# A feed-forward kernel with conditional input: new order of the lists of ScalarE and VectorE in the pairs multiplied plainly, another rotation of the double banks

**Profiler page.** How to read it: one execution, slowest core, us unless ns; L and a number is a source line. 1 busy time by engine, 2 the same in 40 slices (tenths; PEclk the granted TensorE clock), 3 DMA queues, 4 the chain that set the end, 5 groups by cost and what they waited for, 6 DMA issues and landing times.

```text
span 251.7 us, 2921 instructions
## 1 busy us (share of the span) xinstructions
PE 240.6 (96%) x1102; PEld 199.9 (79%) x1102; DVE 173.9 (69%) x208; ACT 133.9 (53%) x184; POOL 1.2 (0%) x5
## 2 busy tenths in 40 slices
PE   8989999999974899999999999999999999999994
PEld 8988888887853678888888888888888888888883
DVE  4899789659858358969999998686971635423053
ACT  5299988965995756977547544190242331313000
POOL 1000000000000000000000000000000000000000
PEclk9999999999998999999999999999999999999999
DMA  6999800466796330562472022020031380000044
GB/s 195 408 410 404 295 0 20 152 247 253 255 309 272 102 148 20 233 249 62 189 252 57 30 85 86 0 83 0 19 97 53 104 313 3 0 0 0 0 165 171
DMA packets 12190, 36.11 MB, mean 143 GB/s; under 512 B 1296, under 2 KB 1808, under 8 KB 12176
## 3 DMA queue, kind: packets, MB, share of 16 engines
q1 hardware_dynamic: 12176, 35.92, 40.0%
HBM read 33.82 MB, written 2.10 MB: 143 GB/s over the span
## 4 chain that ended last, share of the span: by engine, by line
PE 73%; ACT 9%; DVE 9%; DMA 5%; issue 3%; SPq 0%; DVEq 0%; ACTq 0%
PE psum L449 12%; PE psum L453 12%; PE psum L451 12%; PE psum L544 10%; PE psum L543 10%; PE psum L545 10%; DMA ring<-in_m 4%; DVE scratch L1071 2%; PE psum L382 2%; PE psum L384 1%; PE psum L383 1%; ACT ring L673 1%; ACT sign L669 1%; ACT y_high L617 1%; PE psum L410 1%
## 5 line engine op out<-in xcount | busy, mean ns | idle before, releaser
L543 PE MATMUL psum<-w_high,y_high 128*128 128x512 f32 x112 | 43.6, 389 | 0.0
L544 PE MATMUL psum<-w_low,y_high 128*128 128x512 f32 x112 | 43.6, 389 | 0.0
L545 PE MATMUL psum<-w_high,y_low 128*128 128x512 f32 x112 | 43.6, 389 | 0.0
L1040 DVE TENSOR_TENSOR y_low<-hidden,y_high 128x1024 fp32r<-128x1024 f32 x14 | 17.0, 1222 | 25.5 <-ACT y_high L739 25.3
L739 ACT CAST y_high<-hidden 128x1024 fp32r<-128x1024 f32 x14 | 14.7, 1054 | 35.0 <-PE psum L545 35.0
L449 PE MATMUL psum<-y_high,w_high 128*128 128x512 f32 x80 | 31.8, 397 | 0.0
L451 PE MATMUL psum<-y_low,w_high 128*128 128x512 f32 x80 | 31.4, 393 | 0.0
L453 PE MATMUL psum<-y_high,w_low 128*128 128x512 f32 x80 | 31.4, 392 | 0.0
L449 PE MATMUL psum<-y_high,plain_w_high 128*128 128x512 f32 x60 | 23.9, 398 | 6.0 <-ACT hidden L703 4.7
L967 DVE SCALAR_TENSOR_TENSOR ring<-sign,coeff,ring 128x1024 f32<-128x1024 fp8e4 x19 | 24.3, 1278 | 1.1 <-ACT sign L656 1.1
L545 PEld LDWEIGHTS psum<-w_high,y_low 128*128 128x128 f32 x112 | 21.0, 188 | 4.4
(11 more groups left out here) (99 smaller groups left out, 400.2 us busy)
## 6 DMA issues: line engine op xcount, KB each, us to landing
ring<-in_m SPq DMA_DIRECT2D x34, 512.0 KB, 4.8
ring<-in_w SPq DMA_DIRECT2D x9, 512.0 KB, 4.5
hidden<-in_w SPq DMA_DIRECT2D x6, 512.0 KB, 13.1
scratch<-in_w SPq DMA_DIRECT2D x5, 512.0 KB, 4.5
hidden<-in_x SPq DMA_DIRECT2D x2, 1024.0 KB, 7.1
scratch<-in_x SPq DMA_DIRECT2D x1, 2048.0 KB, 9.8
out<-scratch SPq DMA_DIRECT2D x8, 256.0 KB, 2.0
hidden<-in_cond_w SPq DMA_DIRECT2D x1, 256.0 KB, 2.7
```

The source lines that it names most:

```text
L543: nc.tensor.matmul(dst, h_high, w_high[:, w_set, m], start=start, stop=False)
L544: nc.tensor.matmul(dst, h_high, w_low[:, w_set, m], start=False, stop=False)
L545: return nc.tensor.matmul(dst, h_low, w_high[:, w_set, m], start=False, stop=stop)
L1040: nc.vector.tensor_tensor(h_part(y_low, u), hidden_of(u).rearrange("p (h t) -> p h t", h=2), h_part(y_high, u).bitcast(F32), ALU.subtract)\
```

**Timings so far.**

| before | |
|---|---|
| median of 3 runs | 253.83 us |
| the profiled execution's own time | 253.43 us |
| its span | 251.7 us |
| TensorE busy | 240.6 us (96%) |
| VectorE busy | 173.9 us (69%) |
| ScalarE busy | 133.9 us (53%) |
| VectorE, 128x1024 tensor_tensor (L937, L930, L997) | 1.22 us |
| VectorE, 128x1024 scalar_tensor_tensor (L967) | 1.28 us |
| VectorE, c12 and c22 (L1007, L1014), 128x512 | 0.69 us |
| VectorE, the three of sums (L980, L984, L986) | 0.69, 0.42, 0.42 us |
| ScalarE, 128x1024 sign (L669), abs (L673), silu (L703) | 1.06, 1.05, 1.00 us |

**Reference program.**

```python
def _binary_diff_weight(w, base):
    d = w - base
    coeff = jnp.mean(jnp.abs(d))
    return base + coeff * jnp.sign(d)
y = jnp.einsum('bct,bcd->bdt', x, W[condition])
gate = jnp.einsum('bsh,ih->bsi', y, W1)
up = jnp.einsum('bsh,ih->bsi', y, W3)
out = x + jnp.einsum('bsi,hi->bsh', jax.nn.silu(gate) * up, W2)
```

**Patch.** Nothing is computed otherwise. The list of ScalarE and that of VectorE have another order from about pair 1 to pair 5. The double banks go round as 0, 4, 2 in place of 0, 2, 4; for the pairs 5 and 6 (i = 1, 2), p1 now waits for five and six emptied banks in place of six and six. The comparison of staged pair 6 goes into the step of pair 5, each up to 8 into the step after, and that of 9 is a second one in the step of pair 7. `t_high` of T4 stands ahead of the loop and waits for the last plain matmul itself.

```diff
--- before.py
+++ after.py
@@ -57,7 +57,7 @@
     BLOCKS = 14
-    ABSORBED = ({5: 7, 6: 8, 7: 9, 8: 10, 9: 11, 10: 12, 11: 13}, {})
+    ABSORBED = ({5: 6, 6: 7, 7: 8, 8: 10, 9: 11, 10: 12, 11: 13}, {7: 9})
     W1_CHUNKS = [(u * UNIT, PAIR) for u in range(0, TILES - 2, 2)] + [
         ((TILES - 2) * UNIT, UNIT),
@@ -125,7 +125,7 @@
         BASE_BANKS = [0, 4]
         SIGN_BANKS = [2, 0]
-        AB_BANKS = [0, 2, 4]
+        AB_BANKS = [0, 4, 2]
         C_BANKS = [6, 7]
         LAST = [AB_BANKS[(len(SEVEN) - 1 - i) % 3] for i in range(3)]
         LAST_C = [C_BANKS[(len(SEVEN) - 1 - i) % 2] for i in range(2)]
@@ -466,7 +466,7 @@
                 if i == 0:
                     pe.wait_ge(early_gate_ready, 2)
                 elif i < 3:
-                    pe.wait_ge(classic_drained, 2 * len(CLASSIC))
+                    pe.wait_ge(classic_drained, 2 * len(CLASSIC) + i - 2)
                 elif i - 3 < GATE_SEVEN:
                     pe.wait_ge(gate_drained, i - 2)
                 else:
@@ -628,6 +628,8 @@
             def t_high(i, first):
                 act.wait_ge(t_added, i + 1)
+                if first == B12:
+                    act.wait_ge(classic_summed, 4 * len(CLASSIC))
                 nc.scalar.copy(y_high[:, first:first + 2, :], t_full(i)).then_inc(t_high_ready, 1)
             def early_high(u):
@@ -791,10 +793,10 @@
             w1_signs(2)
             early_silu(0)
             plain_high(2)
-            abs_of_diff(0)
             t_high(0, T1)
             classic_silu(1, 0)
             w1_signs(3)
+            abs_of_diff(0)
             early_silu(1)
             t_high(1, T2)
             plain_high(3)
@@ -807,37 +809,36 @@
             abs_of_diff(1)
             plain_high(4)
             classic_silu(2, 0)
+            w1_signs(5)
             sums_high(4)
             signs(2)
-            abs_of_diff(2)
             act.wait_ge(t_low_ready, 1)
             classic_silu(2, 1)
-            w1_signs(5)
+            abs_of_diff(2)
+            fork(4)
+            plain_high(5)
+            w1_signs(6)
             signs(3)
             abs_of_diff(3)
-            fork(4)
-            plain_high(5)
+            keep_p5(4)
             signs(4)
-            abs_of_diff(4)
-            keep_p5(4)
-            w1_signs(6)
-            signs(5)
-            abs_of_diff(5)
             act.wait_ge(t_low_ready, 2)
             act.wait_ge(t_added, 4)
             classic_silu(3, 0)
+            abs_of_diff(4)
             sums_high(5)
             keep_u2(4)
-            signs(6)
-            abs_of_diff(6)
+            t_high(3, T4)
+            signs(5)
             first, second = ABSORBED
             for q in SEVEN[1:]:
                 if q == SEVEN[1]:
                     act.wait_ge(t_low_ready, 3)
                     classic_silu(3, 1)
+                    abs_of_diff(5)
                 elif q - 2 < PAIRS:
                     silu_straight(q - 2)
                 fork(q)
@@ -847,8 +848,6 @@
                 keep_p5(q)
                 if q + 1 in SEVEN:
                     sums_high(q + 1)
-                if q == SEVEN[1]:
-                    t_high(3, T4)
                 if q - 1 < PAIRS:
                     silu_crossed(q - 1)
                 if q == SEVEN[-1]:
@@ -1112,30 +1111,29 @@
             t_add(1)
             early_gate(1)
             plain_low(2)
+            t_low(0, T1)
+            full(3)
             t_add(2)
-            full(3)
-            absorb(1)
-            t_low(0, T1)
             plain_low(3)
             t_low(1, T2)
             full(4)
-            absorb(2)
+            absorb(1)
             sums(4)
             plain_low(4)
             t_low(2, T3)
-            absorb(3)
+            absorb(2)
             sums_low(4)
             full(5)
             t_add(3)
-            absorb(4)
+            absorb(3)
             sums(5)
             plain_low(5)
+            absorb(4)
             absorb(5)
-            absorb(6)
             sums_low(5)
             first, second = ABSORBED
@@ -1146,6 +1144,8 @@
                     full(q + 1)
                 if q in first:
                     absorb(first[q])
+                if q == SEVEN[1]:
+                    t_low(3, T4)
                 if boundary:
                     c22(q - 1)
                     coefficient(q // PAIRS + 1, PAIRS)
@@ -1155,8 +1155,6 @@
                 if not boundary:
                     c22(q - 1)
                 plain_low(q + 1)
-                if q == SEVEN[1]:
-                    t_low(3, T4)
                 if q - 1 >= PAIRS:
                     times_crossed(q - 1)
                 if q + 1 in SEVEN:
```

**Outcome.** New time over old: 0.965, so faster.

| | before | after |
|---|---|---|
| median | 254.19 us (253.4 to 254.56, 4 runs) | 245.17 us (245.09 to 245.29, 4 runs) |
| the profiled execution's own time | 253.43 us | 245.29 us |
| its span | 251.7 us | 243.5 us |
| TensorE busy | 240.6 us (96%) | 239.3 us (98%) |
| mean granted clock, all runs | 0.984 to 0.993 | 0.998 to 1.000 |

The ratio of the times is 0.965 (95% interval 0.9623 to 0.9676): 9.0 us or 3.5% faster. Before, the runs lie 1.2 us apart, after, 0.2 us.

A forecast was written before the change was run, and what follows sets the result against it. TensorE was taken to bound the kernel. 253.83 - 7.9 = 245.9 us, with 0.3 us put back for small waits, gave 246.2 us, range 244.8 to 249.2 us in 8 of 10 cases.

The forecast's parts named there:

- TensorE waits only twice: From the first pair on: 4.72 us before p1 of pair 5, 1.20 us before p4 of pair 4; both would go.
- pair 5 would need only the first emptying of the plain banks: p1 of pair 5: ScalarE reaches pair 3's first `classic_silu` near 68 us, so p1 can start at 73.84 us.
- c22 done at 80.3 us for a p4 at 80.74: VectorE before p4 of pair 4: about 6.2 us of issue from 74.05 us, fitting with 0.4 us to spare.
- 88.60 - 80.74 = 7.9 us: Gain at the start of p4 of pair 4, with later steps keeping their work.
- the loss by the clock: 30 matmuls behind the first wait: 78.72 to 87.40 us at clock 0.80, forecast to take 6.9 us.
- 0.3 us for small waits: Allowance over the whole kernel, added back to 245.9 us.
- a start at 253.83 us: Time of the whole kernel before, from which the 7.9 us gain was subtracted.
- pair 7 has room for a second comparison: Step of pair 7: 1.2 us more of VectorE and 2.1 us more of ScalarE would fit.
- the way to a slower end: Pair 2: late absorb(1) delays signs(1) and `classic_silu`, TensorE stalls, clock falls: 256 us; slower by over 0.5%, chance 0.03.

**Why the prediction was right, and which term was too small.**

The main cause of the 9.0 us is that TensorE, which bounds the kernel, no longer stands still between 73 and 89 us, and so also keeps its clock. Its waits of 4.72 and 1.20 us there are gone, and the clock no longer falls between them. In the profiled executions the first matmul behind the first wait starts 4.98 us earlier, the 30 matmuls from there take 6.80 in place of 8.51 us, and the next one follows them 1.37 us sooner: together 8.06 of the 8.2 us of span that were won. The prediction's steps, one by one:

- It said that TensorE waits only twice, both times where the lists are reordered: 4.72 us for the last plain banks and 1.20 us for T4. The changed kernel has neither; TensorE waits for nothing after its first 1.1 us. A third wait, 0.64 us ahead of the first matmul of the first pair at 16.82 us, was left out of the prediction. The changed kernel does not have it, but starts that matmul later, at 17.07 us, so nothing was won there. Both parts of the change are needed. With the new lists and the old rotation the kernel took 249.15 us (2.2 us of wait in its profiled execution), with the new rotation and the old lists 251.11 us (0.41 and 3.05 us of wait and a fallen clock behind the second), with both 245.17 us. Of the moves within the lists only two were taken back by themselves, T4's and that of the comparison of pair 6; what each of the others is worth was not measured.
- It said that pair 5 would need only the first emptying of the plain banks, near 68 us, and start at 73.84 us. ScalarE ran it at 67.97 us and pair 5 started at 73.74.
- It said that VectorE would just make it, c22 done at 80.3 us for a p4 at 80.74. The rows show 80.27 and 80.54 us. The margin was 0.27 us in place of 0.4, and it held. The durations in the table sum to 6.6 us, not 6.2; the 6.2 us fit because on VectorE an instruction starts some 0.08 us before the recorded end of the one ahead (74.00 to 80.27 us in the rows). The order is what keeps the margin. With T4's two parts back in their old places p4 waited for T4's low part, started at 81.82 us, and the kernel took 246.81 us. With the comparison of pair 6 back ahead of the loop p4 waited for c22, started at 81.57 us, and the kernel took 246.27 us.
- It gave the gain as 88.60 - 80.74 = 7.9 us. The two profiles give 8.06 us to p4 and 8.2 us over the span. The medians give 9.0 us, and here a term was too small: the loss by the clock. It was read from the one profiled execution, where the 30 matmuls took 8.5 in place of 6.9 us, so 1.6 us, and the mean clock was 0.993. Keeping TensorE busy through the gap with 20 matmuls that nobody reads, and changing nothing else, brought the profiled execution down by 1.7 us, but the median from 254.21 to 251.76 us, so by 2.45 us. Of the 16 timed runs of the kernel before that stand beside the experiments, ten had a clock of 0.984 to 0.986 and took 253.57 to 254.76 us (median 254.3), and six had 0.993 and took 253.14 to 254.06 us (median 253.45). The extra 0.8 us goes with the lower clock; where in those runs it fell no trace shows.
- It put back 0.3 us for small waits. There were none. The forecast of 246.2 us lies 1.0 us above the 245.17 us measured: 0.3 us are this term, 0.4 us come from a start at 253.83 us, which is longer than the profiled execution (253.43 us) from which the gain was read, and 0.3 us from a gain of 8.2 in place of 7.9 us.
- It said that pair 7 has room for a second comparison. TensorE waits nowhere behind pair 5, so it had.
- It named as the way to a slower end that the comparison moved back (absorb(1)) would hold up the emptying for pair 2. It did hold up ScalarE for 1.96 us, as ScalarE's timeline of the changed kernel shows, but that emptying still ended at 56.35 us, 1.07 us ahead of the first matmul that needs it (the margin was put at about 1 us):
```profile
52.60 1.06 ACT L671 ACTIVATE sign<-ring 128x1024 fp8e4<-128x1024 f32 x1 [1.96 <-DVE ring L936]
...
55.33 1.02 ACT L705 ACTIVATE hidden<-psum 128x1024 f32<-128x1024 f32 x1
```
TensorE's timeline has that matmul at
```profile
57.42 0.39 PE L382 MATMUL psum<-y_high,w_high 128*128 128x512 f32 x1
```

The clock, in the rows of the kernel before: full up to the gap of 4.7 us, low behind it. From 78.70 to 82.60 us only 10 matmuls ran, at a mean of 0.57 of full speed (length, busy time of PE, PEld, DVE, ACT, POOL, PEclk, DMA share, GB/s):
```profile
78.70:82.60 3.90, 3.88 (x10) 3.08 (x11) 2.13 (x4) 1.43 (x3) 0.00 (x0) 0.57 0.25 101
82.60:87.40 4.80, 4.79 (x21) 3.60 (x19) 1.73 (x3) 3.54 (x5) 0.00 (x0) 0.99 0.29 74
```
The Trainium skill, "TensorE: Matmul & The Clock Gate", section "What's actually happening", says that a gate sets the clock by how busy the engine has been lately, at 1.2 GHz when it has idled and 2.4 GHz when it has been busy. The trace of the kernel with 20 matmuls put into the gap agrees: the same 30 matmuls at the same place ran at 1.00. The same section says that the point after a kernel's start at which the clock rises differs from run to run of one kernel, since the gate's watch is not tied to the program. Behind a gap in the middle the runs differ too: with the new lists and the old rotation one run kept the full clock (247.54 us) and three did not (249.1 to 249.2 us). Whether that has the same reason no run here shows.

**What to carry to other kernels.**

Where TensorE is busy 96% of the time and the other engines follow fixed lists, walk each wait of TensorE back through the list of the engine that ends it, and work the new order out from measured distances between starts, since the durations alone sum to more: here that gave the new starts to within 0.2 us. Give a buffer rotation the order in which its banks come free, and move the awaited work ahead of work that only has to be done some time; either alone leaves the next wait standing. Count a gap of TensorE as its length plus what the clock loses behind it, and price the latter from the clocks of all timed runs, not from the profiled one alone; a copy of the kernel with the gap filled by matmuls that nobody reads measures it.

**What the runs showed that was not expected.**

- With the new lists and the old rotation, a gap of 2.2 us in the profiled execution, the clock stayed full in that run and was lower in the three others (249.15 us in the median of all, 247.49 us with the gap filled). With T4's parts in their old places, a gap of 1.35 us, it stayed at 0.998 to 1.0 in all four. With the new rotation and the old lists, gaps of 0.41 and 3.05 us, it fell in all four runs (0.991 to 0.993). Only the profiled run of each kernel shows the length of its gap.
- Adding 20 matmuls of 0.23 us to the kernel before made it 2.45 us faster.
- The spread between runs mostly goes with the clock: 1.6 us in the 16 runs with the large gap and 1.7 us where the clock fell in three runs of four, but 0.2 to 0.3 us in the kernels whose clock stayed full (245.09 to 245.29, 246.67 to 246.95, 251.69 to 251.94, 247.47 to 247.75). The exception is the kernel whose comparison was put back, with 0.8 us at a clock of 1.0.
